# A four-layer convolution chain: a stage slot of its own for turn 14, the head's three products moved between the last halves, and expert weights mixed in two parts

**Profiler page.** How to read it: one execution, slowest core, us unless ns; L and a number is a source line. 1 busy time by engine, 2 the same in 40 slices (tenths; PEclk the granted TensorE clock), 3 DMA queues, 4 the chain that set the end, 5 groups by cost and what they waited for, 6 DMA issues and landing times.

```text
span 3112.3 us, 122291 instructions
## 1 busy us (share of the span) xinstructions
PE 2889.4 (93%) x51934; PEld 1348.1 (43%) x51934; DVE 1488.0 (48%) x2704; ACT 1160.7 (37%) x1147; POOL 688.0 (22%) x2122
## 2 busy tenths in 40 slices
PE   2999979999899998999989998899988999899999
PEld 0354334543245533455434553345333455334553
DVE  6554445544455444554445454454544545445441
ACT  0443334433344343333433334333343333434334
POOL 2221212212122121222212222222122221222111
PEclk9999999999899998999989999999999999999999
DMA  7777597775977758777597686877768776787645
GB/s 292 211 202 198 174 341 196 205 207 189 316 192 205 213 205 304 191 190 223 225 295 190 183 228 249 273 191 189 200 275 253 193 189 191 300 253 190 172 118 219
DMA packets 115292, 687.24 MB, mean 221 GB/s; under 512 B 30976, under 2 KB 31616, under 8 KB 34048
## 3 DMA queue, kind: packets, MB, share of 16 engines
q0 software_dynamic: 56320, 339.54, 36.6%
q1 hardware_dynamic: 58368, 339.40, 35.6%
HBM read 136.95 MB, written 134.49 MB: 87 GB/s over the span
## 4 chain that ended last, share of the span: by engine, by line
PE 81%; DMA 10%; ACT 3%; issue 3%; DVE 2%; POOL 1%; SPq 0%; DVEq 0%; ACTq 0%; POOLq 0%
PE psum L892 71%; DMA out<-image 8%; PE psum L921 8%; ACT image L557 2%; PE psum L1002 2%; DMA image<-x 1%; DVE stats L673 1%; ACT image L533 1%; PE psum L938 0%; PE psum L1011 0%; PE psum L983 0%; DMA image<-image 0%; POOL image L459 0%; POOL root L383 0%; DVE agg L703 0%
## 5 line engine op out<-in xcount | busy, mean ns | idle before, releaser
L892 PE MATMUL psum<-image,square_w 64*32 64x512 f32 x40960 | 2223.3, 591 | 4.8 <-issue 3.3
L892 PEld LDWEIGHTS psum<-image,square_w 64*32 64x32 f32 x40960 | 1034.8, 106 | 1164.6 <-issue 1157.0
L541 ACT ACTIVATE image<-psum,square_offset 128x1024 f32<-128x1024 f32 x720 | 803.3, 1116 | 1412.2 <-PE psum L892 1275.0
L660 DVE BATCH_NORM_STATS2 stats<-image 128x6 f32<-128x512 f32 x720 | 499.4, 694 | 1020.6 <-ACT image L541 1007.9
L921 PE MATMUL psum<-image,diagonal_w 64*32 64x512 f32 x8192 | 486.4, 618 | 78.9 <-ACT image L557 68.6
L422 POOL DMA_DIRECT2D image<-image x360 | 178.5, 496 | 1459.6 <-PE psum L892 827.9
L661 DVE BATCH_NORM_STATS2 stats<-image 128x6 f32<-128x512 f32 x720 | 487.1, 676 | 0.0
L643 DVE BATCH_NORM_STATS2 raw_stats<-image 128x6 f32<-128x512 f32 x512 | 313.7, 679 | 240.7 <-DMA image<-x 227.4
L557 ACT ACTIVATE image<-psum,offset 128x1024 f32<-128x1024 f32 x232 | 252.5, 1112 | 368.2 <-PE psum L921 188.0
L921 PEld LDWEIGHTS psum<-image,diagonal_w 64*32 64x32 f32 x8192 | 169.0, 110 | 379.0 <-issue 243.9
L424 POOL DMA_DIRECT2D image<-image x360 | 177.2, 492 | 20.3 <-issue 18.1
(11 more groups left out here) (91 smaller groups left out, 544.1 us busy)
## 6 DMA issues: line engine op xcount, KB each, us to landing
image<-image SPq DMA_DIRECT2D x752, 259.0 KB, 5.2
image<-image POOLq DMA_DIRECT2D x744, 259.0 KB, 5.2
image<-x POOLq DMA_DIRECT2D x128, 1036.0 KB, 11.3
out<-image SPq DMA_DIRECT2D x128, 1024.0 KB, 12.2
image<-image POOLq DMA_DIRECT2D x16, 194.2 KB, 3.9
image<-image SPq DMA_DIRECT2D x16, 194.2 KB, 5.5
image<-image POOLq DMA_DIRECT2D x32, 64.8 KB, 4.5
image<-image SPq DMA_DIRECT2D x16, 64.8 KB, 6.3
```

Source lines behind the costliest of these rows:

```text
L541: nc.scalar.activation(image[:, u, 2 * m:2 * m + 2, at:at + W], psum[:, n % 4, :, :], ACT.Identity, bias=square_offset[:, :], scale=1.0).t ...
L660: nc.vector.bn_stats(stats[:, u, 2 * m, :], image[:, u, 2 * m, at:at + W])
L892: last = nc.tensor.matmul(psum[Q * cg:Q * cg + Q, n % 4, h, :], *p[t], start=(t == 0), stop=(t == taps(layer) - 1), tile_position=(SIDE * ...
```

**Timings so far.**

| what | value |
|---|---|
| median of 3 runs | 3106.68 us (3105.14 to 3112.4) |
| the profiled execution | 3114.29 us |
| its span in the trace | 3112.3 us |
| TensorE (PE) busy | 2889.4 us, 93% of the span |
| VectorE (DVE), ScalarE (ACT), GpSimd (POOL) busy | 48%, 37%, 22% |
| the chain that ended last, by engine | PE 81%, DMA 10%, ACT 3%, issue 3%, DVE 2% |
| mean DMA rate | 221 GB/s over the span |

**Task.**

```python
def _L0_conv_ref(x, w_experts, bias, fc_w, fc_b):
    pooled = x.mean(axis=(2, 3))
    routing = softmax(pooled @ fc_w.T + fc_b, axis=1)
    kernels = einsum('bn,noihw->boihw', routing, w_experts)
    xp = pad(x, ((0, 0), (0, 0), (1, 1), (1, 1)), mode='reflect')
    return conv(xp, kernels) + bias      # per image

def _gn(v, G=8, eps=1e-5): ...           # group norm without scale and shift

x = x + _L0_conv_ref(_gn(x), ...)
x = x + _L1_conv_ref(_gn(x), L1_conv_weight)      # 3x3, circular
x = x + _L2_conv_ref(_gn(x), L2_conv_weight)      # 3x3, circular
x = x + _L3_conv_ref(_gn(x), L3_conv_filter_w)    # 5 taps on the diagonal
```

**Change tried.** Four things change. Turn 14 evicts into slot 5, a fourth stage slot, and turn 15 into slot 16 in place of slot 15. The shifted rows of units 0 and 1 of the next image go to slots 4 and 2 in place of 5 and 4, and are copied in the order 0, 2, 1: unit 0's behind half 27, unit 2's behind half 29 and unit 1's behind half 31. TensorE takes the head's three products behind halves 29, 30 and 31 in place of all behind half 31. And the head mixes the 96 columns of the ordinary rows first, forms their weights and the offset, and does the other 192 columns afterwards; only the first half of the last unit of layer 0 waits for the seam's weights.

```diff
 HALVES = 2 * UNITS
 SLOTS = 25
 RAW_SLOTS = (20, 21, 22, 23, 24, *range(6, UNITS - 1), 18, 19)
-FIRST_SLOTS = (5, 4, 3, *(16, 17, 15) * 4)
+FIRST_SLOTS = (4, 2, 3, *(16, 17, 15) * 4)
 PAD = 4
 WP = 518
 LEAN = 3
...
 RING = 3
 RING_SLOTS = (16, 17, 18)
 CAPTURE_SLOTS = (21, 22, 19)
-STAGE_SLOTS = (16, 17, 15)
+STAGE_SLOTS = (16, 17, 15, 5)
 STAGES = len(STAGE_SLOTS)
-TURN_STAGE = (0, 1, 0, 2, 1, 0, 2, 1, 0, 2, 1, 0, 2, 1, 0, 2)
+TURN_STAGE = (0, 1, 0, 2, 1, 0, 2, 1, 0, 2, 1, 0, 2, 1, 3, 0)
 EARLY = (4, 2, 3, 1, 0)
 EARLY_AT = (1, 3, 5, 7, 9)
+FIRST_ORDER = (0, 2, 1)
+MEAN_AFTER, VARIANCE_AFTER, LOGITS_AFTER = 29, 30, 31
 ARRIVAL = (15, 14, 13, 12, 11, 10, 9, 8, 7, 6, 5)
 BUFS = 4
 LAST = 3
...
                             capture(img, layer)
                     end_rows(img, layer)
                 for turn in range(UNITS):
-                    if 12 <= turn < 12 + RING:
+                    if turn >= UNITS - RING:
                         with sp.If(img < N_IMG - 1):
-                            first_rows(img + 1, turn - 12)
+                            first_rows(img + 1, FIRST_ORDER[turn - (UNITS - RING)])
                     store(img, turn)
                     if turn == EDGE_AFTER // 2:
                         store_edges(img)
...
                         if i >= 1:
                             reflect_raw(img + 1, ARRIVAL[i - 1])
                     first_rows(img + 1, 0)
-                    first_rows(img + 1, 1)
-                    first_rows(img + 1, 2)
                     for u in ARRIVAL[-3:]:
                         reflect_raw(img + 1, u)
+                    first_rows(img + 1, 2)
                 inverse_root(layer_level(img + 1, 0))
+                with pool.If(img < N_IMG - 1):
+                    first_rows(img + 1, 1)
 
         @block.scalar
         def _(act):
...
                         act.wait_ge(filled, 1)
                         act.wait_ge(capture_upper, level)
                     for n in range(HALVES):
+                        if layer == 0 and n == 2 * STAGE_SLOTS[3]:
+                            with act.If(img > 0):
+                                level = act.to_reg(img * (out_uses(3) * DMA))
+                                act.wait_ge(filled, 1)
+                                act.wait_ge(x_out[3], level)
                         evict_half(img, layer, n)
                 level = act.to_reg(img + 1)
                 act.wait_ge(filled, 1)
...
                 nc.vector.tensor_scalar(offset[P - Q:P, 1:4], seam_ps, -1.0, mean[P - Q:P, :],
                                         ALU.mult, ALU.add).then_inc(offset_done, 1)
 
+            def mix(img, first, end):
+
+                out = mixed_w[:, first:end]
+                small(img, nc.vector.tensor_scalar(out, expert_w[:, 0, first:end], routing[:, 0:1], None, ALU.mult))
+                small(img, nc.vector.scalar_tensor_tensor(out, expert_w[:, 1, first:end], routing[:, 1:2], out, ALU.mult, ALU.add))
+                small(img, nc.vector.scalar_tensor_tensor(out, expert_w[:, 2, first:end], routing[:, 2:3], out, ALU.mult, ALU.add))
+
             def head(img, c):
 
                 n = layer_level(c, 0)
...
                 dve.wait_ge(exp_done, level)
                 small(img, nc.vector.reciprocal(total[:, 1:2], total[:, 0:1]))
                 small(img, nc.vector.tensor_scalar(routing[:, :], expd[:, :], total[:, 1:2], None, ALU.mult))
-                small(img, nc.vector.tensor_scalar(mixed_w[:, :], expert_w[:, 0, :], routing[:, 0:1], None, ALU.mult))
-                small(img, nc.vector.scalar_tensor_tensor(mixed_w[:, :], expert_w[:, 1, :], routing[:, 1:2], mixed_w[:, :],
-                                                          ALU.mult, ALU.add))
-                small(img, nc.vector.scalar_tensor_tensor(mixed_w[:, :], expert_w[:, 2, :], routing[:, 2:3], mixed_w[:, :],
-                                                          ALU.mult, ALU.add))
+                mix(img, 0, SQUARE_COLS)
+                weights(square_w[:, 0:SQUARE_COLS], mixed_w[:, 0:SQUARE_COLS], eye_sq[:, 0:SQUARE_COLS]).then_inc(weights_done, 1)
+                move_square(img, 0, n)
+                mix(img, SQUARE_COLS, EXPERT_COLS)
                 seam = mixed_w[:, SQUARE_COLS:2 * SQUARE_COLS]
                 small(img, nc.vector.tensor_tensor(seam, seam, mixed_w[:, 2 * SQUARE_COLS:], ALU.add))
-                weights(square_w[:, :], mixed_w[:, 0:2 * SQUARE_COLS], eye_sq[:, 0:2 * SQUARE_COLS]).then_inc(weights_done, 1)
-                move_square(img, 0, n)
+                weights(square_w[:, SQUARE_COLS:], seam, eye_sq[:, SQUARE_COLS:2 * SQUARE_COLS]).then_inc(seam_done, 1)
 
             dve.wait_ge(consts_in, 4 * DMA)
             nc.vector.memset(square_offset[:, :], 0.0)
...
                 n = 2 * u + m
                 if n >= 4:
                     pe.wait_ge(evicted, evict_level(img, layer, n - 4))
+                if layer == 0 and (u, m) == (UNITS - 1, 0):
+                    pe.wait_ge(seam_done, img + 1)
                 if m == 0:
                     pe.wait_ge(padded[layer], padded_level(img, layer, u + 1))
                     pe.wait_ge(lower_in[ring_of(u)], square_level(img, layer, u))
...
                     diagonal_half(img, n)
                     if n == EDGE_AFTER:
                         edge_columns(img)
-                raw_group_mean(img + 1)
-                variance(img + 1)
-                routing_logits(img + 1)
+                    if n == MEAN_AFTER:
+                        raw_group_mean(img + 1)
+                    if n == VARIANCE_AFTER:
+                        variance(img + 1)
+                    if n == LOGITS_AFTER:
+                        routing_logits(img + 1)
                 keep_busy(psum[:, 3, 1, P:P + EXPERT_COLS], IDLE_HEAD)
                 pe.wait_ge(weights_done, layer_level(img + 1, 0))
                 flat_square(0)
```

More of the change, by code:

```diff
@@ L52 @@
 DMA = 16
-SMALL_STEPS = 54
+SMALL_STEPS = 57
 WHOLE, LAST_PART = 0, 1
@@ L158, in build @@
         weights_done = sem("weights_done")
+        seam_done = sem("seam_done")
         dve_step = sem("dve_step")
```

**Effect.** About level: a run takes 0.19% more time than it did.

| | before | after |
|---|---|---|
| median | 3106.03 us (20 runs, 3100.48 to 3112.4) | 3112.21 us (20 runs, 3099.66 to 3120.01) |
| ratio | | 1.0019, 95% interval 1.0011 to 1.0027 |

The change made the kernel slower by about 6 us. The profiled execution of the changed kernel was the quickest of its 20 (3099.66 us, span 3098.0 us), and that of the kernel before was slower than its median (3114.29 us). The spans alone would tell the opposite of the medians. So the rows are used for places and mechanisms, the medians for verdicts, and the changed kernel was measured and profiled once more.

The account below looks back on a forecast made before the run. TensorE was taken as the limit inside the layers, unchanged. Savings of 1 to 2 us in each of seven passages, about 2 in the last head and 2 to 3 from loads made some 15 us: 3092 us, range 3077 to 3107.

Parts of the forecast that it names:

- TensorE is the limit inside the layers: Inside the layers: TensorE is the limit there and nothing changes.
- the change acts on the seven passages: Passages between images: the change works on about 13 us, from the next image's aggregated statistics to `flat_square`.
- The aggregate isn't ready when half 29 ends: Passages: TensorE now stands still ahead of the mean, with halves 30 and 31 still to do.
- the products behind the pause run slowly: Passages, behind TensorE's pause: two halves' worth of products run slowly; half 30 put at 3.5 us, half 31 at 2.5.
- the head takes about 11 us in place of 13: Passages, from the aggregate to `flat_square`: mean, halves 30 and 31, variance, logits and the rest come to 11 us.
- the filler: Passages, TensorE's work behind the logits: takes 4.36 us and ends near 12 us from the aggregate.
- 1 to 2 us go per passage: Each passage between images: the net saving is 1 to 2 us.
- Mixing 96 columns first: In the head: mixing 96 columns in place of 288 should save over 1 us more.
- The last head: Last head, which needs no loads: gives about 2 us.
- Loads land earlier: Loads: land earlier because unit 0's shifted rows leave their way; 2 to 3 us added to the saving.
- The strongest way to the other side: Passages, DMA full: unit 1's rows start behind half 31 and turn 14's store; 3 us late in each makes 3115 us.

**Why the prediction was wrong.**

Forecast was 3092 us, about 15 us faster; measured were 3112.21 us against 3106.03 us, 6 us slower. The cause of the loss is the new places and order of the next image's first shifted rows and of the last two stages. With that part alone undone the kernel took 3098.5 us where the changed one took 3112.86 us on the same chip.

What TensorE waits for in the changed kernel is the shifted rows of unit 1. They may start only behind half 31, land in the mean 8.7 us behind `flat_square`, the product that ends the head, and are wanted 5.7 us behind it. In all, TensorE waited 26.1 us for shifted rows where it had waited 1.1 us, and 22.8 us of that ahead of unit 1, where the kernel before had not waited at all.

A second limit lies hidden behind this one. Unit 3's rows go to slot 16, which turn 15's store, the image's last, now reads, so they start only when that store has landed. In that same execution TensorE never waited for them, as the wait ahead of unit 1 had put off unit 3's products. With turn 14's store issued behind unit 1's rows and nothing else, the waits ahead of unit 1 fell to 1.2 us, 13.2 us came up ahead of unit 3, and the kernel took 3115.01 us. With turn 15 staged in slot 5 as well, all waits for rows came to 7.6 us and the kernel took 3089.04 us, against 3102.39 us for the kernel before on that chip. With turn 15 in slot 5 and nothing else it took 3104.99 us, where the changed kernel on that chip took 3112.86 us. Why this alone should give 8 us is not shown, as the traces have no wait ahead of unit 3 in either.

Point by point:

- TensorE is the limit inside the layers, and the change acts on the seven passages. Right for layers 1 and 2: from the end of layer 0 to the start of layer 3 an image took 209 us before and after. Not for layer 0, whose start the change made wait: 87.2 us before, 91.4 us changed.
- The aggregate isn't ready when half 29 ends, TensorE stands still, the products behind the pause run slowly, and the head takes about 11 us in place of 13, with the filler ending near 12; 1 to 2 us go per passage. Right in what happens, and nearly in size: the head took 10.7 and 10.3 us in the two traces of the changed kernel where it had taken 13.0 us, so 2.3 and 2.7 us went. Half 30 took 3.45 us behind a pause of 4.66 us, but 2.45 us behind one of 3.67 us. The filler was put too high, at 4.36 us: it took 2.67 us and ended 8.9 us behind the aggregate in the passage from image 1 to image 2. The Trainium skill, TensorE: Matmul & The Clock Gate, section "Part 1: The HAM clock gate (the "warmup" mystery)", says that an idle array falls to 1.2 GHz; the trace agrees with a granted clock of 0.50 behind a pause of 5 us.
- Mixing 96 columns first saves over 1 us more. Nearly: from the routing to `flat_square` 2.7 us became 1.7 us. Kept alone it gave 3100.36 us against 3103.09 us, which is not clear of noise.
- The last head gives about 2 us. It gave 3.2 us: from the last layer 3's weights to the end 73.6 us before, 70.4 us changed.
- Loads land earlier, 2 to 3 us in all, as unit 0's rows leave their way. Not shown. The aggregate came 72.3 us behind the start of layer 3 in the changed kernel, but 72.3 and 72.6 us behind it too in two kernels with the rows in their old places.
- The strongest way to the other side: DMA is full, unit 1's rows start only behind half 31 with turn 14's store ahead of them, and 3 us late in each passage makes 3115 us. This is the step that failed: the prediction named it with nearly its size, and put it at nothing in the sum, with 0.11 for a slower kernel. The rows came 3.0 us late in the mean (8.7 less 5.7), TensorE waited 3.3 us per passage for them (22.8 / 7), and the time came within 3 us of that sentence's. The trace of the kernel before had the answer. A store landed 10 to 19 us behind its issue there, and the second copy of unit 1's rows in SyncE's queue, issued with stores under way, 14.4 to 20.3 us behind its own in the seven passages. The view of the one issued at 810.0, in the passage from image 1 to image 2, says:

```profile
DMA to landing us min/median/max: 16.5/16.5/16.5
```

  Issued 3 us ahead of `flat_square` and wanted at 5.7 us, such a copy has 9 us. A term of that size belongs into the sum, against a gain of 1 to 2 us per passage.
- What the prediction didn't see at all: turn 15 in slot 16 ties unit 3's rows to the last store. SyncE's queue waited 17.8 us for it over seven passages, where the kernel before had 1.2 us. To TensorE this cost nothing as long as it waited ahead of unit 1.

That late rows and not the head set the start of layer 0 shows also from the other side. With the products put back behind half 31 the head was shorter still (8.8 us), all waits for rows stood ahead of unit 1, 36.6 us in an execution that took 3124.04 us, and the kernel took 3109.58 us as the median.

In the changed kernel's passage from image 2 to image 3 both of unit 1's second copies were late, SyncE's 12.9 us and GpSimd's 12.5 us from issue to landing, although only SyncE's queue had a store ahead. The Trainium skill, DMA: Bandwidth & Descriptors, section "Queues, rings and completion order", says that each DMA engine takes turns between the queues that have work, packet by packet. The runs fit this: with turn 14's store issued behind unit 1's rows, SyncE's second copy took 5.6 to 9.6 us where it had taken 8.2 to 14.3 us, and GpSimd's 5.4 to 7.6 us where it had taken 7.2 to 13.0 us, so a store in one queue slowed the copy in the other too. The turns themselves no run shows.

**What to carry to other kernels.**

Where a buffer is moved to free an early step, list who fills the new place, from when it may start, and who waits for what was there before; then set the time that each copy has against what such a copy takes in that stretch of the trace, with the DMA full, and not in a quiet one. A copy needed first should not be the last to start, and a ring slot needed first should not be the one that the last store reads. A wait can hide the next limit behind it, which then shows no wait of its own in the trace. Where one edit of two only moves a wait from one unit to the next, try both together before blaming the total traffic: apart they gave 3104.99 and 3115.01 us, together 3089.04 us.

**What the runs showed of the hardware that was not expected.**

A copy of 259 KB between slots, 5.2 us from issue to landing in the median of the whole execution, took 8.2 to 14.3 us in the full stretch as the second copy of unit 1's rows in SyncE's queue, and 7.2 to 13.0 us in GpSimd's, which had no store. In the kernel before, unit 1's second copy took 14.4 to 20.3 us in SyncE's queue and 10.0 to 12.8 us in GpSimd's. A pause of 5 us in TensorE cost, beside itself, half the speed of the products behind it: 40 records in 3.92 us against 80 in 4.00 us.
